# The last block's ELU as (E - 1) min r between two top-8 searches, with its input added by an accumulating DMA

**Profiler page.** How to read it: one execution, slowest core, us unless ns; L and a number is a source line. 1 busy time by engine, 2 the same in 40 slices (tenths; PEclk the granted TensorE clock), 3 DMA queues, 4 the chain that set the end, 5 groups by cost and what they waited for, 6 DMA issues and landing times.

```text
span 2129.0 us, 40058 instructions
## 1 busy us (share of the span) xinstructions
PE 1932.9 (91%) x11697; PEld 1730.3 (81%) x11697; DVE 1803.3 (85%) x6335; ACT 1441.2 (68%) x2760; POOL 227.7 (11%) x200
## 2 busy tenths in 40 slices
PE   5999699999999999999999999999999677787774
PEld 5888589999999889999999888888888566676663
DVE  4778878888999898989888999999997567789997
ACT  3777566776766677676667677777776366666665
POOL 1111101011000001001100011111111100000000
PEclk8889899999999999999999999999999699989997
DMA  5566511111111211111111222222222345533332
GB/s 176 188 208 207 200 43 62 48 64 64 64 65 58 92 58 65 64 64 60 56 65 60 94 73 77 81 54 84 84 75 63 126 192 205 203 117 131 118 128 79
DMA packets 103033, 213.78 MB, mean 100 GB/s; under 512 B 7906, under 2 KB 65296, under 8 KB 102928
## 3 DMA queue, kind: packets, MB, share of 16 engines
q1 hardware_dynamic: 100624, 204.13, 25.9%
q0 software_dynamic: 2304, 8.39, 2.6%
HBM read 52.06 MB, written 16.78 MB: 32 GB/s over the span
## 4 chain that ended last, share of the span: by engine, by line
PE 61%; DVE 25%; issue 5%; ACT 3%; DMA 3%; SPq 1%; DVEq 1%; POOLq 0%; POOL 0%; ACTq 0%
PE bank L1202 10%; PE bank L1151 8%; PE bank L1153 7%; PE bank L1152 7%; PE bank L1166 6%; PE bank L1169 6%; PE bank L1168 6%; DVE stats L746 3%; PE bank L1178 3%; DVE masked L843 2%; PE bank L1264 2%; PE bank L1233 2%; DVE y L970 2%; DVE attn L883 2%; PE bank L1248 2%
## 5 line engine op out<-in xcount | busy, mean ns | idle before, releaser
L1166 PE MATMUL bank<-w_hi,act_hi 128*128 128x256 f32 x1536 | 450.6, 293 | 1.4 <-DVE act_lo L993 1.4
L1169 PE MATMUL bank<-w_hi,act_lo 128*128 128x256 f32 x1536 | 433.7, 282 | 0.0
L1168 PE MATMUL bank<-w_lo,act_hi 128*128 128x256 f32 x1536 | 432.6, 282 | 0.0
L549 ACT ACTIVATE act<-bank,vec 128x512 f32<-128x512 f32 x384 | 264.8, 690 | 234.1 <-PE bank L1153 216.4
L491 POOL TENSOR_TENSOR rstd<-var_eps,neg_half 128x4 f32<-128x4 f32 x160 | 193.3, 1208 | 1662.0 <-DVE var_eps L754 1662.0
L1151 PE MATMUL bank<-h_hi,w_hi 128*128 128x512 f32 x768 | 312.4, 407 | 17.8 <-DVE h_lo L984 10.9
L993 DVE TENSOR_TENSOR act_lo<-act,act_hi 128x512 fp32r<-128x512 f32 x384 | 257.0, 689 | 71.7 <-ACT act_hi L550 64.1
L1153 PE MATMUL bank<-h_hi,w_lo 128*128 128x512 f32 x768 | 305.4, 398 | 0.0
L1152 PE MATMUL bank<-h_lo,w_hi 128*128 128x512 f32 x768 | 305.1, 397 | 0.0
L1166 PEld LDWEIGHTS bank<-w_hi,act_hi 128*128 128x128 f32 x1536 | 290.0, 189 | 7.8 <-DVE act_lo L993 2.2
L1168 PEld LDWEIGHTS bank<-w_lo,act_hi 128*128 128x128 f32 x1536 | 289.9, 189 | 5.5
(11 more groups left out here) (101 smaller groups left out, 3412.4 us busy)
## 6 DMA issues: line engine op xcount, KB each, us to landing
x_front<-state SPq DMA_DIRECT2D x80, 512.0 KB, 3.3
x_mix<-state SPq DMA_DIRECT2D x80, 512.0 KB, 2.9
state<-y SPq DMA_DIRECT2D x56, 512.0 KB, 2.9
act<-in_adj_dram SPq DMA_DIRECT2D x32, 512.0 KB, 4.8
state<-elu_r SPq DMA_DIRECT2D x24, 512.0 KB, 2.9
x_front<-in_x_dram SPq DMA_DIRECT2D x16, 512.0 KB, 4.7
x_mix<-in_x_dram SPq DMA_DIRECT2D x16, 512.0 KB, 5.5
x_outer<-y SPq DMA_DIRECT2D x16, 512.0 KB, 4.3
```

Of the source, the lines that this page charges most:

```text
L549: act_e.activation(act[:, ft % 2, :], HID[ft % 4][:, :], ACT.Gelu, bias=vec[:, c:c + 1])
L1166: pe.matmul(o, act_hi[:, ft % 4, col], w2_hi[:, ft, :], start=(ft == 0 and t % 2 == 0), stop=False, skip_group_check=True)
L1168: pe.matmul(o, act_hi[:, ft % 4, col], w2_lo[:, ft, :], start=False, stop=False, skip_group_check=True)
L1169: last = pe.matmul(o, act_lo[:, ft % 4, col], w2_hi[:, ft, :], start=False, stop=(ft == FT - 1), skip_group_check=True)
```

**Starting point.**

| what | value |
|---|---|
| median of 3 runs | 2127.99 us (2125.98 to 2131.23) |
| profiled execution | 2130.57 us, span 2129.0 us |
| PE busy | 1932.9 us (91%) |
| VectorE (DVE) busy | 1803.3 us (85%) |
| ScalarE (ACT) busy | 1441.2 us (68%) |
| GpSimd (POOL) busy | 227.7 us (11%) |
| 1950 to 2000 us, in the last block | PE 41.09, DVE 45.98, ACT 35.59, POOL 3.45 us of 50 |

**Reference program.**

```
Wh = h @ W
e = leaky_relu(Wh @ a1 + (Wh @ a2).T, 0.2), masked by adj
attention = softmax(e)
kth = top_k(attention, 16)[0][:, :, -1:]
attention = where(attention < kth, 0, attention)
x = layernorm(x + elu(attention @ Wh))
```

**Modification.** In the last block y = x + min(E - 1, r). VectorE makes min(E - 1, r) in one pass, between match-replace and the second top-8 search of the next unit; the first pass is gone there. GpSimd then issues a DMA that adds x from the state, and the statistics wait for it. The load of x into `x_mix` is gone for this block. The waits for the store of y's buffer are done by SyncE in two more places.

```diff
@@ sync: store
+                if b == 4:
+                    sp.wait_ge(y_saved, 16 * y_store(g, b))
+                    sp.sem_inc(taken, 1)
+                elif b == TOPK and known(g, LAST + 1):
+                    sp.wait_ge(out_saved, 16 * (g - LAST))
+                    sp.sem_inc(taken, 1)
@@ sync: step
-                if cur not in FFN and mid is not None:
+                if cur not in FFN and mid is not None and mid != TOPK:
@@ gpsimd: step
+                if cur == TOPK:
+                    pool.wait_ge(y_ready, k + 1)
+                    pool.sem_inc(taken, 1)
+                    pool.dma_start(y[:, par, :, :], state[:, rows(k - LAST), :], accum_op=ALU.add).then_inc(x_added, 16)
@@ vector: keep_top
-            def keep_top(g):
+            def keep_top(g, late, par, prev):
...
                 last.then_inc(top_step, 1)
+                if late is not None:
+                    residual(late, par, prev, TOPK)
                 dve.wait_ge(top_step, n + 2)
@@ vector: residual
-                if b in PROJ:
+                if b == TOPK:
+                    dve.wait_ge(elu_exp, proj_unit(g, b) + 1)
+                    dve.scalar_tensor_tensor(out=out, in0=elu_e[:, :, :], scalar=-1.0, in1=elu_r[:, :, :],
+                                             op0=ALU.add, op1=ALU.min).then_inc(y_ready, 1)
+                elif b in PROJ:
@@ vector: moments_of_y
-            def moments_of_y(g, par):
+            def moments_of_y(g, par, b):
                 dve.wait_ge(y_ready, g + 1)
+                if b == TOPK:
+                    dve.wait_ge(x_added, 16 * (g - LAST + 1))
                 layer_norm(0, g, y[:, par, :, :])
@@ vector: step
+                if cur == TOPK and mid is None:
+                    residual(k, par, prev, cur)
                 if mid == TOPK:
-                    keep_top(k + 1)
+                    keep_top(k + 1, k if cur == TOPK else None, par, prev)
...
-                if cur in PROJ:
+                if cur == 0:
                     elu_first(k, cur)
                 if cur is not None and cur not in FFN:
-                    residual(k, par, prev, cur)
-                    moments_of_y(k, par)
+                    if cur != TOPK:
+                        residual(k, par, prev, cur)
+                    moments_of_y(k, par, cur)
```

More of the change, by code:

```diff
@@ L184, in graph_stack @@
         elu_sum = sem("elu_sum")
+        x_added = sem("x_added")
         y_ready = sem("y_ready")
@@ L1091, in step @@
                     residual(k + 1, 1 - par, cur, mid)
-                    moments_of_y(k + 1, 1 - par)
+                    moments_of_y(k + 1, 1 - par, mid)
                     scale_shift_h(k + 1, mid - 1, y[:, 1 - par, :, :])
```

**Outcome.** The edit cost 1.2% of the run time.

The changed kernel takes 2153.38 us (median of 4 runs, 2152.06 to 2154.62) against 2127.78 us before (4 runs, 2125.98 to 2131.23). The ratio is 1.0118, with a 95% interval of 1.0103 to 1.0132: 1.2% slower. The span of the profiled execution grew from 2129.0 to 2152.4 us.

The account below looks back on a forecast made before the run. VectorE, almost without a gap in the last block, was taken as the bound, with ScalarE deciding more after the change; +16 us over 14 steady pairs and +10 us at the end, together +26, gave 2154 us, range 2142 to 2166.

Parts of the forecast that it names:

- In the old place both passes together are worth only about 1.25 to 1.65 us, because the weights wait for the second exponential.: Last block's pairs, between exponents' bias and next weights: dropping both 1.23 us passes gains 1.25 us, about 1.65 in other-parity pairs.
- The new place costs 2.6 us: 1.24 of pass and 1.5 of wait, less a gap of 0.15.: VectorE behind match-replace: one new 1.24 us pass plus 1.5 us waiting for the ELU's exponential half, less 0.15 gap.
- Net 1.15 us a pair, 16 us.: Last block's 14 steady pairs: cost of the new place less gain from the old, +1.15 us each, +16 us.
- In steady pairs other passes cover the accumulating DMA.: Last block's steady pairs: 6.1 us of top-8, masking and score passes cover the DMA's 5.9 us landing, 1 us to spare.
- In the last two pairs it lies open, 3.6 and 6 us, together 10 us.: Last two pairs, DMA landing uncovered: statistics about 3.6 us later in the next to last, 6 us in last, +10 us.
- If ScalarE brought the ELU forward, 2133 us.: Strongest rival: VectorE's wait vanishes, pairs gain 0.35 us, 5 in all, tail gives back 10; 2133 us; within 0.3%: 5%.

**Why the prediction was right.**

Main cause. The change put VectorE's one remaining ELU pass at a point of each pair where its input is not there yet. ScalarE had first to finish the previous pair's layer norm (2.08 us), which VectorE releases only after the softmax weights, and then to make both halves of the ELU (1.53 and 1.56 us). With ScalarE's order alone turned round, the ELU ahead of that layer norm, the kernel took 2128.67 us instead of 2153.38, level with the 2127.78 of before. Of the 23.4 us that the profiled execution grew, 15.9 lie in 14 steady pairs of the last block: what that place costs, less what the dropped pass gives. The other 7.6 lie behind them, where nothing covers the landing of the accumulating DMA. The kernel before was not run with ScalarE's order turned round, so how much of the 24.7 us that order would give there is not known; that the place costs time under the old order is shown by itself, by the 33.1 us below.

- **"In the old place both passes together are worth only about 1.25 to 1.65 us, because the weights wait for the second exponential."** Right. With the DMA left out (x not added) and the one pass in the old place, the kernel took 2110.28 us: one dropped pass brought 17.6 us over 14 pairs, 1.25 each. With the second dropped as well (2106.93 us) it was 0.25 each more, 1.5 for both, and the rest became a wait of about 1 us for the exponential. In the changed kernel the weights start 3.46 us behind the exponents' bias, at the end of that exponential.
- **"The new place costs 2.6 us: 1.24 of pass and 1.5 of wait, less a gap of 0.15."** Right. The trace has a pass of 1.22 us behind a wait of 1.58 us. The place alone, measured without the DMA (2147.12 us with the pass in the new place, 2110.28 in the old), cost 33.1 us in 14 pairs, 2.36 each; that is the 2.6 us less the 0.25 that taking the pass out of the old place gives back.
- **"Net 1.15 us a pair, 16 us."** Right: 15.9 us, 1.14 a pair. In this sum the dropped pass is 17.6 us of gain and the place 33.1 us of loss, and the DMA adds 0.4. VectorE's busy time fell by 19.0 us meanwhile, and the kernel did not get it: in each pair VectorE now stands and waits for ScalarE twice, 1.6 and 1.3 us at the longest.
- **"In steady pairs other passes cover the accumulating DMA."** Right for this kernel. Without the DMA the pairs took 249.7 instead of 250.1 us. But the cover is thin. With the pass moved behind the second search (2143.3 us) the DMA had 1.4 us less cover and in seven of 13 pairs landed 6.6 to 6.9 us after its issue, instead of 4.6, and the statistics waited for it 26.3 us over the 13 pairs.
- **"In the last two pairs it lies open, 3.6 and 6 us, together 10 us."** The mechanism was right, the size was off. The term that was mis-sized is the landing time: I took 5.9 us from the kernel's other accumulating DMA, which reads from DRAM; this one reads the state, which lies in SBUF, and landed in 4.6. The end cost 7.6 us, with waits of 2.20 and 5.23 us. Left out, the DMA gave back 6.3 us. Place by place the loss is 15.9 plus 7.6, 23.5 us, where 26 was forecast; that the medians, 25.6 us apart, come closer to it than that is luck.
- **"If ScalarE brought the ELU forward, 2133 us."** The run with that order took 2128.67 us (0.9987 to 1.0006 of before). The direction was right and my figure 4 us too high: against the kernel before the pairs gain 0.6 us each, 8.5 us together, not 0.35, and the end gives back 6.6 us, not 10. Why a pair gains more than the 0.35 us was not followed up.

The Trainium skill, in the page "DMA: Bandwidth & Descriptors", section "Anatomy of one DMA — SWDGE (gpsimd) path", gives about 2.0 us plus bytes over 436 GB/s for a DMA that GpSimd issues. For these 512 KB that would be an estimate of 3.2 us; the trace has 4.6 us for the accumulating one from SBUF and 5.9 for that from DRAM, so the measurement decides. Its section "Rules for kernel authors" sends every accumulating DMA to GpSimd, where both kernels issue theirs, and another of its rules has DMAs of all issuing engines interleave on the same 16 DMA engines. The run with the pass behind the search agrees with the latter, as far as its landings of 6.6 to 6.9 us beside loads that SyncE issued can show it.

**What to carry to other kernels.**

Before a pass is moved, look up when its input is ready by the row of its producer, and what that producer's engine must do first: here 1.25 us saved a pair cost 2.36 us in the new place, and a swap of two groups of instructions on the producer took the loss away. Work dropped from an engine that is busy 9 parts in 10 can still count for less than its length; follow the next wait behind the dropped pass, since of two passes of 1.23 us only one and a fifth counted. A DMA that replaces work in a pipelined loop is free only where other work covers its landing, and the last pairs have none; look also at which other DMAs are issued beside it.

**What the runs showed of the hardware.**

An accumulating DMA of 512 KB issued by GpSimd took 4.6 us (median) to land with its source in SBUF and 5.9 us with its source in DRAM; with a load of the same size issued within 0.4 us of it, it took 6.6 to 6.9 us (seven times in two traces; one landing of 6.8 us had no load that near), with a store of the same size issued within 0.2 us 5.4 us (twice). From the end of VectorE's pass to the first statistics it is 5.23 us in the last pair, of which 0.6 us lie before GpSimd's issue begins. And a caution in reading: the changed kernel's last pass is put down as waiting for a DMA of the output, [5.12 <-DMA out_dram<-y], but it starts 0.1 us after the row of E on ScalarE ends (2136.13 plus 1.56 is 2137.69):

```profile
2136.13 1.56 ACT L582 ACTIVATE y<-bank,inv_late 128x256 f32<-128x256 f32 x4
```

The pass waits for several semaphores, and the one that the profile names is not the one that held it.
